# A second copy of the softmax weights, kept in PSUM, in a graph attention layer

## What was changed

ScalarE makes the weights twice, first into PSUM (`p_ps`), then into `s_buf`, and does so in slot 0 ahead of the copy of `selT` instead of at the end of the slot. The message product reads the weights from `p_ps` and runs eight slots behind instead of nine; the sums stay ten behind. The penalty matmul moves from slot 1 to slot 0, ahead of the transpose of the differences, and no longer waits for the weights. One scan (`fwd2`) goes ahead of the message product in slot 3.

```diff
-        carry_ps = pm[:, 3, P + 4:P + 6]
-        turned_ps = pm[:, 3, 2 * P:3 * P]
+        carry_ps = pm[:, 3, P + 2:P + 4]
+        turned_ps = pm[:, 3, P + 4:2 * P + 4]
+        p_ps = pm[:, 3, 2 * P + 4:2 * P + 4 + TILES * HEADS]
...
# ScalarE, between the Exp of z_ps and the copy of selT (was at the end of the slot)
+                    b = i.shift(-2)
+                    if g == 0 and b.exists:
+                        act.wait_ge(turned_done, b.count(1, 1))
+                        act.activation(p_ps, turned_ps[:, 0:TILES * HEADS], ACT.Exp)
+                        act.activation(s_buf[:, b.buf, :, D:ROW],
+                                       turned_ps[:, 0:TILES * HEADS].rearrange("p (j h) -> p j h", h=HEADS),
+                                       ACT.Exp).then_inc(p_done, 1)
...
# TensorE
-                    if g == 1 and b.exists:
-                        pe.wait_ge(steps_in[b.half], b.half_uses(32))
-                        if b.positive(1):
-                            pe.wait_ge(p_done, b.count(1))
-                        pe.sem_inc(pe_passed, 1)
-                        pe.matmul(pen_ps, rep[:, :], steps[:, b.half, :], start=True, stop=True).then_inc(pen_done, 1)
...
-                    b = i.shift(-2)
+                    b, a = i.shift(-2), i.shift(-1)
                     if g == 0 and b.exists:
                         pe.wait_ge(diff_done, b.count(1, 1))
+                    if g == 0 and a.exists:
+                        pe.wait_ge(steps_in[a.half], a.half_uses(32))
+                        pe.sem_inc(pe_passed, 1)
+                        pe.matmul(pen_ps, rep[:, :], steps[:, a.half, :], start=True, stop=True).then_inc(pen_done, 1)
+                    if g == 0 and b.exists:
                         pe.transpose(turned_ps, diff[:, :], ident[:, :]).then_inc(turned_done, 1)
...
# VectorE
+                    if g == 3 and before.exists:
+                        dve.wait_ge(carry_done, before.count(1, 1))
+                        dve.tensor_tensor_scan(fwd2[:, :], pen_ps[:, 0:P], logit[:, :], carry_ps[:, 0:1],
+                                               ALU.add, ALU.max).then_inc(fwd2_done, 1)
+
-                    j, h = behind(i, g, 9)
+                    j, h = behind(i, g, 8)
                     if j.exists:
                         dve.wait_ge(p_done, j.count(1, 1))
-                        held = s_buf[:, j.buf, h:TILES:GROUPS, :]
-                        sent = held[:, :, 0:D].rearrange("p j (h c) -> p j h c", h=HEADS)
-                        dve.tensor_tensor(sent, sent, held[:, :, D:ROW][:, :, :, None].broadcast_to(
-                            [P, width(h), HEADS, HD]), ALU.mult).then_inc(msg_done, 1)
+                        sent = s_buf[:, j.buf, h:TILES:GROUPS, 0:D].rearrange("p j (h c) -> p j h c", h=HEADS)
+                        weights = p_ps.rearrange("p (j h) -> p j h", h=HEADS)[:, h:TILES:GROUPS, :]
+                        dve.tensor_tensor(sent, sent, weights[:, :, :, None].broadcast_to([P, width(h), HEADS, HD]),
+                                          ALU.mult).then_inc(msg_done, 1)
```

More of the change, by code:

```diff
@@ L1196, in slot @@
                                                ALU.add, ALU.max).then_inc(scan_done, 1)
[L1197 to L1200, removed]
                     if g == 3 and coming.exists:
```

## The program it belongs to

```python
# 12500 nodes, 200000 edges sorted by dst, D = 256, 8 heads of 32
sent = einsum('ed,dhk->ehk', nodes[senders], Wi) + bi
recv = einsum('ed,dhk->ehk', nodes[receivers], Wj) + bj
logits = einsum('ehk,k->eh', mish(sent + recv), a_w) + a_b
unnorm = exp(logits - segment_max(logits, receivers)[receivers])
weights = unnorm / segment_sum(unnorm, receivers)[receivers]
out = segment_sum(sent * weights[:, :, None], receivers)
return layernorm(x + out)
```

## The kernel as it stood

| what | value |
|---|---|
| time, median of 3 | 2611.11 us (2608.65 to 2613.18) |
| profiled execution | 2610.05 us, span 2608.4 us |
| TensorE matmul (PE), busy | 2324.3 us, 89% |
| VectorE (DVE) | 2146.3 us, 82% |
| ScalarE (ACT) | 2054.6 us, 79% |
| GpSimd (POOL) | 1960.2 us, 75% |
| chain that ended last | POOL 50%, issue 22%, PE 11%, DVE 9%, DMA 4%, ACT 2% |
| granted TensorE clock, mean | 0.988 of full |

### Profiler output for the unedited kernel

How to read it: one execution, slowest core, us unless ns; L and a number is a source line. 1 busy time by engine, 2 the same in 40 slices (tenths; PEclk the granted TensorE clock), 3 DMA queues, 4 the chain that set the end, 5 groups by cost and what they waited for, 6 DMA issues and landing times.

```text
span 2608.4 us, 61128 instructions
## 1 busy us (share of the span) xinstructions
PE 2324.3 (89%) x17807; PEld 1758.5 (67%) x17807; DVE 2146.3 (82%) x5603; ACT 2054.6 (79%) x3301; POOL 1960.2 (75%) x1829
## 2 busy tenths in 40 slices
PE   3996899899989899999899989998999899989997
PEld 2775666676666666666676667666766676667665
DVE  4885788888888888888888888888888888888886
ACT  1444988888888888888888888888888888888884
POOL 2666777777777777777777777777777777777772
PEclk8998999999999999999999999999999999999999
DMA  6886443433333333434333334333334334333431
GB/s 178 287 297 209 119 117 116 119 114 116 115 114 117 114 114 114 117 115 117 114 116 116 115 116 114 117 116 116 115 115 117 117 114 116 116 116 114 119 108 49
DMA packets 167573, 330.18 MB, mean 127 GB/s; under 512 B 46331, under 2 KB 92001, under 8 KB 167378
## 3 DMA queue, kind: packets, MB, share of 16 engines
q0 software_dynamic: 90208, 252.28, 32.0%
q1 hardware_dynamic: 77202, 76.35, 10.1%
HBM read 273.42 MB, written 56.64 MB: 127 GB/s over the span
## 4 chain that ended last, share of the span: by engine, by line
POOL 50%; issue 22%; PE 11%; DVE 9%; DMA 4%; ACT 2%; POOLq 1%; DVEq 0%; SPq 0%; ACTq 0%
POOL s_buf L657 50%; PE z_ps L848 4%; PE pm L951 3%; DMA s_buf<-sent_rows,src_i 2%; DVE s_buf L1176 2%; DVE sel L1167 1%; DVE h_buf L1112 1%; DVE e_buf L1139 1%; PE pm L903 1%; DMA received_rows<-rhl 1%; PE z_ps L888 1%; ACT e_buf L767 1%; PE pm L924 1%; PE z_ps L891 1%; PE z_ps L857 1%
## 5 line engine op out<-in xcount | busy, mean ns | idle before, releaser
L657 POOL DMA_INDIRECT s_buf<-sent_rows,src_i x1605 | 1841.0, 1147 | 495.8 <-issue 483.7
L951 PE MATMUL pm<-s_buf,sel 128*128 128x264 f32 x3210 | 807.3, 393 | 4.2 <-DVE y L1181 4.0
L1112 DVE SCALAR_TENSOR_TENSOR h_buf<-e_buf,z_ps 128x512 f32<-128x512 f32 (+1 forms) x856 | 537.0, 649 | 229.2 <-ACT e_buf L752 164.9
L951 PEld LDWEIGHTS pm<-s_buf,sel 128*128 128x128 f32 x3210 | 576.9, 190 | 96.4 <-DVE s_buf L1176 5.4
L888 PE MATMUL z_ps<-ident,s_buf 128*128 128x128 f32 x3210 | 503.8, 277 | 140.9 <-DMA s_buf<-sent_rows,src_i 94.9
L767 ACT ACTIVATE e_buf<-e_buf 128x1024 f32<-128x1024 f32 (+1 forms) x428 | 430.1, 1005 | 233.8 <-DVE e_buf L1139 229.0
L891 PE MATMUL z_ps<-selT,r_buf 128*128 128x512 f32 (+1 forms) x1712 | 587.1, 424 | 0.0
L888 PEld LDWEIGHTS z_ps<-ident,s_buf 128*128 128x128 f32 x3210 | 387.7, 141 | 295.6 <-issue 185.6
L1176 DVE TENSOR_TENSOR s_buf<-s_buf 128x1024 f32<-128x1024 f32 (+1 forms) x428 | 489.9, 1145 | 0.0
L752 ACT ACTIVATE e_buf<-e_buf 128x512 f32<-128x512 f32 (+1 forms) x856 | 468.1, 596 | 6.9
L757 ACT ACTIVATE e_buf<-z_ps 128x1024 f32<-128x1024 f32 (+1 forms) x428 | 411.1, 960 | 78.4 <-PE z_ps L891 78.0
(11 more groups left out here) (107 smaller groups left out, 1465.0 us busy)
## 6 DMA issues: line engine op xcount, KB each, us to landing
r_buf<-received_rows SPq DMA_DIRECT2D x107, 256.0 KB
s_buf<-sent_rows,src_i POOLq DMA_INDIRECT x1605
received_rows<-rhl POOLq DMA_DIRECT2D x98, 256.0 KB, 3.3
x_buf<-in_x_dram SPq DMA_DIRECT2D x106, 128.0 KB, 2.1
out_dram<-y_buf SPq DMA_DIRECT2D x106, 128.0 KB
sent_rows<-sr POOLq DMA_DIRECT2D x98, 128.0 KB, 3.1
xt<-in_x_dram SPq DMA_DIRECT2D x97, 128.0 KB, 3.5
sel<-dst_padded POOLq DMA_DIRECT2D x3, 781.5 KB, 5.9
```

The lines of the kernel that those rows point to most:

```text
L657: pool.indirect_dma_start(out=s_buf[:, k, t, 0:D], out_offset=None, in_=s_dram, in_offset=bass.IndirectOffsetOnAxis(ap=src_i[:, k, t:t + 1 ...
L951: last = pe.matmul(acc_ps, sel[:, j.buf, t, :], s_buf[:, j.buf, t, :], start=t == 0, stop=h == GROUPS - 1 and t + GROUPS >= TILES)
L1112: dve.scalar_tensor_tensor(h_buf[:, par, hf, 0:w], e_buf[:, par, hf, 0:w], 0.5, z_ps[:, par, hf, 0:w], ALU.subtract, ALU.mult).then_inc(h_ ...
```

## Forecast, written ahead of the run

GpSimd was taken to bound the kernel at 21.8 us a window, then TensorE: 19.9 us of work plus some 0.7 of gaps, 20.6. Saving 107 x 1.2, about 128 us, gives 2483 us, between 2420 and 2555.

## On the chip

Change in run time: -3.4%.

| | before | after |
|---|---|---|
| time, median | 2611.36 us (2608.65 to 2613.18) | 2523.26 us (2518.20 to 2523.52) |
| ratio | 1 | 0.9659, 95% interval 0.9642 to 0.9676 |
| span of the profiled execution | 2608.4 us | 2521.9 us |
| GpSimd busy | 1960.2 us, 75% | 1723.1 us, 68% |
| chain that ended last | POOL 50%, issue 22%, PE 11%, DVE 9% | PE 30%, DVE 25%, ACT 23%, issue 18%, POOL 0% |

The change takes 88 us off, where 128 were forecast. The first view of the changed kernel answers to the earlier trace rows: its gathers by line, 1000 to 2000 us (count, busy us, mean ns, idle before).

The account below looks back on a forecast made before the run.

Parts of the forecast that it names:

- 18.6 us: GpSimd's time for a window if no gather is disturbed: 15 x (0.94 + 0.30); other VectorE work was put on top, giving 19.5.
- its ring with ScalarE and VectorE: TensorE's loop of dependence with ScalarE and VectorE, claimed to leave TensorE some 0.7 us of gaps a window.
- the forecast's own time: Whole kernel after the change: predicted at 2483 us, between 2420 and 2555.
- the forecast's mean: Window length predicted after the change: 20.6 us instead of 21.8.
- The way to the other side: Gathers' wait stays, and ScalarE, held for the transpose behind the penalty matmul, delays each window 0.5 us: 2665 us; slower 0.08.
- The other half of that case: At GpSimd's gathers: their wait has a cause other than VectorE's SBUF-only operations and stays; part of the 2665 us case.

## Looking back

### Why the forecast had the cause and the direction, and its gain was 40 us too large

**The cause.** The forecast read the gathers' long times as waits behind VectorE's message product with both operands in SBUF, and said that a PSUM operand ends them. That is what happened: gathers begun under a product lost 106.2 us in 960 before and 0.5 us after, at almost the same number of meetings (157 and 155), and with the operand alone put back into `s_buf`, all moves kept, they lost 58.7 us. The main cause of the 88 us is that GpSimd, whose 15 gathers and their gaps filled 21.8 us of a 21.84 us window, no longer sets the pace: at 999 ns a gather it needs 15 x 1.30 = 19.5 us, and half of the chain that ended last (POOL 50%) went to 0%. The forecast gave 19.5 us too, as an estimate above 18.6 us without a working; the 36.4 us of waits that are left in 960 fall to gathers that began under no message product.

The Trainium skill states the rule, in "SBUF — State Buffer", section "SBUF: two separate sides": VectorE and GpSimd share a pair of ports, and a VectorE operation with two SBUF inputs locks it against a GpSimd operation that reads SBUF. The gather reads its indices (`src_i`) there. The trace agrees: 1.95 us for a gather begun 0.08 us into a product from SBUF, 0.95 us for one begun 0.08 us into a product with a PSUM operand.

**What the forecast did not see: a second way to the same gain.** It gave the whole gain to the operand and took the moves of order for accompaniment. With the operand put back and all moves kept, the kernel still took only 2542.6 us, so with the moves in place the operand is worth some 20 of the 88 us. One move gives nearly all that the moves give, the scan ahead of the product in slot 3: alone in the kernel before it gave 2546.5 us, since the product then starts 0.13 us behind a gather's start instead of 0.27 us ahead of one. The earlier message alone (2619.9 us) and the earlier penalties alone (2607.8 us) gave nothing. The two ways do not add up: the scan's move alone took off 64 us by its ratio, the operand with the other moves and the scan at its old place 47, all together 88. The operand frees all gathers wherever the products fall; with it, and eight windows in a turn, the kernel takes 2479.8 us with the scan at its old place and 2483.7 us with the scan moved. So the operand suffices without the scan's move, and the moved scan is a lucky place that the operand makes needless. Whether the scan's move would come as far without the operand, with eight windows in a turn, was not run; its undisturbed windows took 20.35 us against 20.28.

**The step that failed.** "TensorE cannot run without gaps; its ring with ScalarE and VectorE should leave it some 0.7 us a window. So 20.6 us instead of 21.8." The term had no working, and it was mis-sized: the windows came to 21.06 us, 1.2 us above the 19.9 us of TensorE's work. Nor do the gaps lie where the forecast put them. An undisturbed window was better than forecast, 20.28 us, or 0.4 us above TensorE's work. But the windows run in a loop with four of them in a turn, and at the start of every turn VectorE sits idle for 2.9 us. Of 92 windows, 21 took 22.71 us for that, and 16 of those behind them took 21.55 us, where TensorE's granted clock fell to 0.50 after it had stood still for 2 us. That is (21 x 2.43 + 16 x 1.27) / 92 = 0.78 us a window above 20.28. The same idle time was in the trace of the kernel before, hidden: with eight windows in a turn instead of four that kernel took 1.002 of its time (1.001 to 1.003), while the changed kernel went from 0.9659 to 0.9524. Freed of GpSimd's pace, the loop's start became the cost. That the changed kernel with half the turns takes the forecast's own time, 2483.7 us, is chance: its undisturbed windows are shorter than the forecast's mean, and ten long ones make up for it.

The Trainium skill, "Runtime: NRT & Kernel Launch", section "Instruction fetch mechanics", says that a taken branch whose target is not at hand makes the engine wait for its instructions. The trace agrees in its times: at each of 21 turns one packet of the DMA queue that the profile calls "instruction" starts 1.0 to 1.3 us after VectorE's branch, and VectorE goes on 2.0 to 2.1 us later. With the operand in PSUM and the scan at its old place two such packets follow each other, and the idle time is 5.2 us.

**The way to the other side.** ScalarE did come to wait for the transpose ahead of its copy of selT (0.81 us a window), as the forecast's slow case had it, but the undisturbed windows take 20.28 us, 0.4 us above TensorE's work, so it cost no more than that. The other half of that case, a wait of another cause that stays, did not come.

### What to carry to other kernels

When an engine's instruction has a fast and a slow time, look at what other engines were doing when the slow ones began: here a gather that began inside a product ended some 0.82 us after it, wherever it began. A collision of two steady rhythms can be undone by shifting one operation or by removing what collides; here only the second left no wait in every order of work that was run (58.7 us of waits or more without it, at most 0.5 with it, in 960), and a run with each alone tells which of them a gain belongs to. Before forecasting a new bound, look for stalls that the old bound hides, such as the start of a loop's turn, and give them a term of their own.

### What the runs showed of the hardware

- A gather issue that begins 0.13 us ahead of a product from SBUF is not held up (0.95 us), nor is the product (1.19 us); one that begins inside it ends some 0.82 us after the product's end. So it is the early part of the issue that must be clear of a product.
- VectorE's idle time at the start of a turn differed between nearly equal programs: 2.9 us in the changed kernel, with one packet of the "instruction" queue in it, 5.2 us with one scan at another place, with two packets in it. A 38 us difference between two orders of work lay in the turns alone, and it vanished with fewer turns (2479.8 and 2483.7 us).
- After some 2 us without work TensorE's granted clock fell to 0.50 in 16 of 21 turns, and a sum of eight matmuls took 3.52 us instead of 1.95. In the other five turns it stood still as long and the clock stayed at 1.00.
